# Routed FFNs: routing weights spread over the partitions by DMA from a DRAM scratch instead of by selection matmuls

## What was changed

The selection matrix, its two weight pieces and the selection matmuls are gone. VectorE writes the whole float32 weights beside their two parts into SC2, so that the same transpose brings them out; ScalarE copies these 16 rows to SBUF (SCX); SP stores them to a DRAM scratch and loads, for each pair of experts, 2 rows repeated 64 times each into one of three SBUF buffers of 128x512. Silu and Relu write back into the gate bank in place; VectorE multiplies the up bank by the spread buffer, and that product by the gate bank, both for the same block in turn (before, the second product ran one block later). In FFN2 the gate ring grows from two banks to four. A gate bank is free when h_ready is reached. SP's queue is shared by weight pieces and spread loads. In STEPS_AT the last routing step moves a block or two earlier in FFN0 and FFN2.

```diff
@@ STEPS_AT
-            8: {0: (0, 4), 1: (1, 5), 2: (11, 2), 3: (6, 3, 7), 4: (8,), 6: (9,), 7: (10,)},
+            8: {0: (0, 4), 1: (1, 5), 2: (11, 2), 3: (6, 3, 7), 4: (8,), 5: (9,), 6: (10,)},
             9: {0: (0, 4), 1: (5,), 2: (1,), 3: (6,), 5: (7, 11, 2, 8), 6: (9,), 7: (3, 10)},
-            16: {0: (0,), 1: (4,), 2: (1,), 3: (5,), 4: (11,), 5: (6,), 7: (7,), 8: (8,), 9: (2,), 10: (9,), 11: (3,), 14: (10,)},
+            16: {0: (0,), 1: (4,), 2: (1,), 3: (5,), 4: (11,), 5: (6,), 7: (7,), 8: (8,), 9: (2,), 10: (9,), 11: (3,), 12: (10,)},
@@ front_dve, step 9
                     i = nc.vector.tensor_tensor(cut_(sc2, k, 1), src_(k), cut_(sc2, k, 0), ALU.subtract)
+                whole = SC2[:, :, 2 * NH:3 * NH].rearrange("p t (e d) -> p t e d", d=D_)
+                for k in parts:
+                    i = nc.vector.tensor_copy(whole[:, k, :, 0] if D_ == 1 else whole[:, k.start, :, :], src_(k))
@@ front_act, step 10
                 a.wait_ge(weights_t, r + 1)
+                if r:
+                    a.wait_ge(rows_stored, 16 * r)
+                rows = slice(2 * NH, 3 * NH)
+                nc.scalar.activation(SCX[rows, :], R[rows, :], ACT.Copy).then_inc(weights_row, 1)
                 nc.scalar.activation(SCT[:, bass.ds(c % 2 * CH, CH)], R[:, :], ACT.Copy)\
                     .then_inc(weights_sb, 1)
@@ buffers
+        G4, Y2 = [G[0], G[1], SP[:, :], U[1]], [Y[:, :], U[0]]
+        SPB = [buf[0], buf[1], SPX[:, :]]
@@ ffn_first
-            if in_stage(f, c, b, 2):
-                pe.wait_ge(act_done, n - 1)
-            mm3(G[n % 2][:, :], wh(f.up, b * P), (chunk(XH, c, PAD), chunk(XL, c, PAD)), True, True)\
+            if deep_of(f):
+                if in_stage(f, c, b, 4):
+                    pe.wait_ge(h_ready, n - 3)
+                elif b >= 2:
+                    body_start(pe, f.tail, 0)
+            elif in_stage(f, c, b, 2):
+                pe.wait_ge(h_ready, n - 1)
+            mm3(first_bank(f, n)[:, :], wh(f.up, b * P), (chunk(XH, c, PAD), chunk(XL, c, PAD)), True, True)\
@@ ffn_activate
-                nc.scalar.activation(act_out(f, n), G[n % 2][:, :], ACT.Silu).then_inc(act_done, 1)
+                nc.scalar.activation(bank_, bank_, ACT.Silu).then_inc(act_done, 1)
...
-                nc.scalar.activation(act_out(f, n), G[n % 2][:, :], ACT.Relu, bias=raw("b1_2", b, 1))\
-                    .then_inc(act_done, 1)
+                nc.scalar.activation(bank_, bank_, ACT.Relu, bias=raw("b1_2", b, 1)).then_inc(act_done, 1)
@@ ffn_pe
-            def spread(c, b):
...
-                nc.tensor.matmul(spread_bank(f, c, b), WE[:, o:o + P], SCT[:, bass.ds(c % 2 * CH, CH)],
-                                 start=True, stop=True).then_inc(spread_full, 1)
...
-                for at_ in lagged(f, c, b, 1 if f.gate else 0):
-                    spread(*at_)
@@ ffn_dve
-                nc.vector.tensor_tensor(MO[n % 2], AO[n % 2], U[n % 2][:, :], ALU.mult).then_inc(mul_done, 1)
+                nc.vector.tensor_tensor(MO[n % 2], other, U[n % 2][:, :], ALU.mult).then_inc(mul_done, 1)
...
-                    nc.vector.tensor_tensor(hidden(f, n), src, spread_bank(f, c, b), ALU.mult).then_inc(h_ready, 1)
+                    other = MO[n % 2] if f.gate else spread_wait(v, f, c, b)
+                    nc.vector.tensor_tensor(hidden(f, n), other, first_bank(f, n)[:, :], ALU.mult).then_inc(h_ready, 1)
@@ SP
+            def spread(f, c, b):
+                g_ = spread_no(f, c, b)
+                if b == 0:
+                    r = f.router0 + c
+                    sp.wait_ge(weights_row, r + 1)
+                    sp.dma_start(rows_dram[r % 2 * NH:r % 2 * NH + NH, :], SCX[2 * NH:3 * NH, :]).then_inc(rows_stored, 16)
+                    sp.wait_ge(rows_stored, 16 * (r + 1))
...
+                if g_ >= 3:
+                    f2 = FFNS[(g_ - 3) // (8 * NC)]
+                    c2, s2 = divmod((g_ - 3) % (8 * NC), 8)
+                    n2 = block_no(f2, c2, s2 * f2.spread_every + f2.spread_every - 1)
+                    sp.wait_ge(h_ready if deep_of(f2) else mul_done, n2 + 1)
+                at_ = (f.router0 + c) % 2 * NH + 2 * (b // f.spread_every)
+                sp.dma_start(SPB[g_ % 3], bcast(rows_dram[at_:at_ + 2, :].unsqueeze(1), [2, P // 2, CH]))\
+                    .then_inc(spread_loaded[g_ % 3], 16)
```

More of the change, by code:

```diff
@@ L99, in pieces @@
         for name in names:
-            kind = "exact" if name in EXACT_AT else "split"
-            at, n = (EXACT_AT if kind == "exact" else SPLIT_AT)[name]
+            if name in EXACT_AT:
+                continue
+            kind = "split"
+            at, n = SPLIT_AT[name]
             for k in range(0, n, PIECE):
@@ L161, in build @@
         WL = sb("WL", [P, NSPLIT], F32R)
-        WE = sb("WE", [P, NEXACT], F32R)
+        SCX = sb("SCX", [P, CH])
+        SPX = sb("SPX", [P, CH])
         WR = sb("WR", [P, NRAW])
@@ L273, in build @@
         weights_sb = sem("weights_sb")
+        weights_row = sem("weights_row")
+        rows_stored = sem("rows_stored")
+        rows_dram = nc.dram_tensor("weight_rows", (2 * NH, CH), F32).ap()
         y_full = sem("y_full")
@@ L282, in build @@
         mul_done = sem("mul_done")
-        spread_full = sem("spread_full")
+        spread_loaded = [sem(f"spread_loaded{k}") for k in range(3)]
         act_done = sem("act_done")
@@ L810, in block_no @@
             return f.block0 + f.blocks * c + b
-        AO = [buf[0], buf[1]]
         MO = [buf[2], buf[3]]
@@ L818, in build, with first_bank, spread_no, spread_wait @@
         MADE_H, MADE_L = (w_[:, _end - 2 * CH:_end] for w_ in (WH, WL))
-        AO4, HO4 = [buf[k] for k in range(4)], [buf[4 + k] for k in range(4)]
+        HO4 = [buf[4 + k] for k in range(4)]
         HI4 = [rbuf[0][:, :], rbuf[1][:, :], MADE_H[:, 0:CH], MADE_H[:, CH:2 * CH]]
         LO4 = [rbuf[2][:, :], rbuf[3][:, :], MADE_L[:, 0:CH], MADE_L[:, CH:2 * CH]]
-        SP2, Y2 = [SP[:, :], U[1]], [Y[:, :], U[0]]
+        G4, Y2 = [G[0], G[1], SP[:, :], U[1]], [Y[:, :], U[0]]
+        SPB = [buf[0], buf[1], SPX[:, :]]
         def deep_of(f):
             return f is FFN2
-        def act_out(f, n):
-            return AO4[n % 4] if deep_of(f) else AO[n % 2]
+        def first_bank(f, n):
+            return G4[n % 4] if deep_of(f) else G[n % 2]
+        def spread_no(f, c, b):
+            return f.spread0 + f.spread * c + b // f.spread_every
+        def spread_wait(eng, f, c, b):
+            g_ = spread_no(f, c, b)
+            eng.wait_ge(spread_loaded[g_ % 3], 16 * (g_ // 3 + 1))
+            return SPB[g_ % 3]
         def hidden(f, n):
@@ L838, in parts @@
             return (HI4[n % 4], LO4[n % 4]) if deep_of(f) else (rbuf[n % 2][:, :], rbuf[2 + n % 2][:, :])
-        def spread_bank(f, c, b):
-            return SP2[b // f.spread_every % 2] if deep_of(f) else SP[:, :]
         def sum_bank(f, c):
@@ L898, in ffn_weights @@
                     pe.wait_ge(piece_ready, READY_AT[name])
-            pe.wait_ge(piece_ready, READY_AT["sel16"])
             if f.experts == 8:
@@ L919, in ffn_activate @@
             a.wait_ge(first_full, n + 1)
-            if f.gate:
-                if in_stage(f, c, b, 2):
-                    a.wait_ge(mul_done, n - 1)
-                nc.scalar.activation(act_out(f, n), G[n % 2][:, :], ACT.Silu).then_inc(act_done, 1)
-            else:
-                if in_stage(f, c, b, 4):
-                    a.wait_ge(h_ready, n - 3)
-                nc.scalar.activation(act_out(f, n), G[n % 2][:, :], ACT.Relu, bias=raw("b1_2", b, 1))\
-                    .then_inc(act_done, 1)
+            bank_ = first_bank(f, n)[:, :]
+            if b == f.plain_block:
+                a.wait_ge(h_ready, n - 1)
+                nc.scalar.activation(MO[n % 2], bank_, ACT.Silu).then_inc(act_done, 1)
+            elif f.gate:
+                nc.scalar.activation(bank_, bank_, ACT.Silu).then_inc(act_done, 1)
+            else:
+                nc.scalar.activation(bank_, bank_, ACT.Relu, bias=raw("b1_2", b, 1)).then_inc(act_done, 1)
         def taken_early(f, c, b):
@@ L975, in down @@
                     if f.experts == 8:
+                        pe.wait_ge(weights_sb, f.router0 + c + 1)
                         s = SCT[:, bass.ds(c % 2 * CH, CH)]
@@ L1002, in ffn_pe @@
                         pe.wait_ge(phase_weights, 2)
-                        pe.wait_ge(act_done, f.block0 + NC * f.blocks)
+                        pe.wait_ge(h_ready, f.block0 + NC * f.blocks - 2)
                         lin_phases(pe, 0)
@@ L1061, in gate @@
                 n = block_no(f, c, b)
-                v.wait_ge(act_done, n + 1)
                 v.wait_ge(second_full, n + 1)
@@ L1065, in gate @@
                     v.wait_ge(h_ready, n - 1)
-                nc.vector.tensor_tensor(MO[n % 2], AO[n % 2], U[n % 2][:, :], ALU.mult).then_inc(mul_done, 1)
+                if b == f.plain_block:
+                    v.wait_ge(act_done, n + 1)
+                    other = MO[n % 2]
```

(84 more changed lines are left out.)

## The program it belongs to

```
# FFN0: 16 experts of width 64, top 4 of softmax(x @ gate_w.T), renormalised
# FFN1: 16 experts of width 64, top 2 of sigmoid, times 2.5, plus one shared expert
act = silu(einsum('th,ehi->tei', x, w1)) * einsum('th,ehi->tei', x, w3)
out = einsum('teh,te->th', einsum('tei,eih->teh', act, w2), scores)
# FFN2: 8 experts of width 256, top 2 of softmax, relu
h   = relu(einsum('nd,edh->enh', x, W1) + b1)
out = einsum('end,ne->nd', einsum('enh,ehd->end', h, W2) + b2, comb)
```

## The kernel as it stood

| what | value |
|---|---|
| time, median of 2 runs | 818.06 us (816.05 to 820.07) |
| the profiled execution: its time, its span | 824.99 us, 823.2 us |
| busy in the span: PE, DVE, ACT, POOL | 719.4, 619.5, 530.9, 380.7 us |
| share of the chain that ended last: PE, DVE, POOL, ACT | 47%, 21%, 13%, 10% |
| mean granted TensorE clock | 0.929 |
| DMA traffic | 11.67 MB |

### Profiler output for the unedited kernel

How to read it: one execution, slowest core, us unless ns; L and a number is a source line. 1 busy time by engine, 2 the same in 40 slices (tenths; PEclk the granted TensorE clock), 3 DMA queues, 4 the chain that set the end, 5 groups by cost and what they waited for, 6 DMA issues and landing times.

```text
span 823.2 us, 12167 instructions
## 1 busy us (share of the span) xinstructions
PE 719.4 (87%) x4018; PEld 470.5 (57%) x4018; DVE 619.5 (75%) x1441; ACT 530.9 (64%) x834; POOL 380.7 (46%) x394
## 2 busy tenths in 40 slices
PE   3989899879888889999778999998899989998887
PEld 2767677545565468777556777763333333333666
DVE  6887876764656667877767779988988967886784
ACT  5355466855565465564636667777788777878675
POOL 5727755430523135545219987765233334421330
PEclk9989999975778599999869999999999999999999
DMA  4200000110101000000001000000000000000001
GB/s 143 79 13 18 14 16 14 42 27 14 27 14 33 1 2 1 0 1 1 0 1 39 1 2 0 1 1 0 1 1 1 1 0 1 1 1 1 2 0 52
DMA packets 9614, 11.67 MB, mean 14 GB/s; under 512 B 720, under 2 KB 5712, under 8 KB 9552
## 3 DMA queue, kind: packets, MB, share of 16 engines
q1 hardware_dynamic: 9552, 10.89, 4.6%
HBM read 9.84 MB, written 1.05 MB: 13 GB/s over the span
## 4 chain that ended last, share of the span: by engine, by line
PE 47%; DVE 21%; POOL 13%; ACT 10%; issue 9%; DMA 0%; DVEq 0%; ACTq 0%; POOLq 0%
POOL rbuf L1109 3%; PE up_banks L1417 3%; PE y_bank L767 3%; POOL WL L2350 2%; PE gate_banks L767 2%; PE gate_banks L769 2%; PE gate_banks L768 2%; PE y_bank L769 2%; DVE B L1929 2%; PE y_bank L768 2%; DVE B L1927 2%; PE up_banks L767 2%; POOL small L509 2%; PE up_banks L769 2%; PE up_banks L768 2%
## 5 line engine op out<-in xcount | busy, mean ns | idle before, releaser
L1109 POOL TENSOR_TENSOR rbuf<-B,rbuf 128x512 fp32r<-128x512 f32 x96 | 124.2, 1296 | 81.6 <-ACT rbuf L1025 80.9
L1066 DVE TENSOR_TENSOR B<-B,up_banks 128x512 f32<-128x512 f32 x68 | 46.5, 684 | 38.2 <-PE up_banks L769 21.8
L923 ACT ACTIVATE B<-gate_banks 128x512 f32<-128x512 f32 x68 | 40.5, 597 | 52.9 <-PE gate_banks L769 51.7
L1082 DVE TENSOR_TENSOR B<-B,spread_bank 128x512 f32<-128x512 f32 x96 | 64.8, 679 | 11.8 <-PE spread_bank L964 4.6
L1025 ACT ACTIVATE rbuf<-B 128x512 fp32r<-128x512 f32 x100 | 62.5, 625 | 13.9 <-DVE B L1082 11.0
L767 PE MATMUL gate_banks<-XH,WH 128*128 128x512 f32 x152 | 66.3, 437 | 0.0
L769 PE MATMUL gate_banks<-XH,WL 128*128 128x512 f32 x152 | 62.2, 409 | 0.0
L768 PE MATMUL gate_banks<-XL,WH 128*128 128x512 f32 x152 | 61.9, 407 | 0.0
L508 POOL TENSOR_SCALAR small<-small 128x4 f32<-128x4 f32 x32 | 8.4, 263 | 113.3 <-DVE small L398 112.9
L927 ACT ACTIVATE B<-gate_banks,WR 128x512 f32<-128x512 f32 x64 | 43.8, 686 | 22.3 <-PE gate_banks L769 21.8
L1939 ACT ACTIVATE B<-B,VEC 128x1024 f32<-128x1024 f32 x48 | 54.9, 1144 | 0.0
(11 more groups left out here) (381 smaller groups left out, 2187.0 us busy)
## 6 DMA issues: line engine op xcount, KB each, us to landing
STG<-in_w_split SPq DMA_DIRECT2D x27, 256.0 KB, 2.7
X<-in_x SPq DMA_DIRECT2D x4, 256.0 KB, 4.5
out<-X SPq DMA_DIRECT2D x4, 256.0 KB, 2.3
WR<-in_w_raw SPq DMA_DIRECT2D x1, 524.5 KB, 4.0
STG<-in_w_exact SPq DMA_DIRECT2D x2, 256.0 KB, 2.8
STG<-in_w_split SPq DMA_DIRECT2D x5, 64.0 KB, 1.9
STG<-in_w_split SPq DMA_DIRECT2D x1, 192.0 KB, 2.3
STG<-in_w_split SPq DMA_DIRECT2D x1, 128.0 KB, 2.1
```

What stands on the lines that cost most here:

```text
L923: nc.scalar.activation(act_out(f, n), G[n % 2][:, :], ACT.Silu).then_inc(act_done, 1)
L1066: nc.vector.tensor_tensor(MO[n % 2], AO[n % 2], U[n % 2][:, :], ALU.mult).then_inc(mul_done, 1)
L1082: nc.vector.tensor_tensor(hidden(f, n), src, spread_bank(f, c, b), ALU.mult).then_inc(h_ready, 1)
L1109: e_.tensor_tensor(lo, hidden(f, n), hi.bitcast(F32), ALU.subtract).then_inc(hl_ready, 1)
```

## Forecast, written ahead of the run

It took TensorE to set the pace in the three routed FFNs, VectorE and GpSimd close behind in the third. Gains of 9, 11 and 4 us less 5 us for cold starts gave -19 us, 818 to 799 us, range 786 to 814.

## Measured

The edit cost 29.8% of the run time.

The changed kernel took 1061.39 us (median, 1054.32 to 1069.13), the kernel before 817.36 us (812.98 to 828.93). The ratio is 1.298, 95% interval 1.292 to 1.304: 244 us slower.

A forecast was written before the change was run, and what follows sets the result against it.

The forecast's parts named there:

- Each spread load at 2.7 us, hidden behind two blocks of work: Routed FFNs: later spread loads take 2.7 us each, with two blocks' time and three buffers to hide them.
- The chunk's chain of copy, store and first load: Each chunk start: 0.63 + 1.9 + 2.7 = 5.2 us, hidden within a stage; cold starts of first and third FFN cost 5 us.
- strongest way to slower: All twelve chunk starts: chain stands open because VectorE delivers weights late, 62 us against a gain of 24, giving 856 us.
- The gain from the selection matmuls, 24 of 40 us of TensorE: Routed FFNs: removing 96 matmuls frees some 40 us of TensorE, gaining 9, 11 and 4 us by FFN.
- TensorE sets the pace: Three routed FFNs: TensorE, busy 87.32 of 95, 82.22 of 85 and 94.77 of 100 us, sets the pace in different degrees.
- the gate bank held longer: Routed FFNs: gate banks held until the second multiplication, or the next engine, end the gain; no separate size given.

## Review

### Why the prediction was wrong

The main cause of the slowdown is that every spread load ran on two of the 16 DMA engines. Its source is written as two rows by 64 repeats, so its outermost dimension has size 2. A load of 256 KB then takes 5.3 us of both engines, and the loads come one behind the other. A step of the routed FFNs that needs one (a block, or two in the third) takes 5.3 us at the median in all three, where it took 3.0, 2.9 and 4.0 us on average before. Three runs pin it. With each load cut into two DMAs whose outermost dimension is 64, same rows, same bytes, the kernel took 858.2 us instead of 1061.4. With these two DMAs but the 64 written as 2 x 32 it took 1085.1 us, and as 4 x 16 896.3 us (one run each, but the differences are far above the spread of 2% between runs of one kernel).

The packet records of the second FFN show the engines at work. In the changed kernel, and with 2 x 32, exactly two packets of 2 KB were under way in 85% of the time. With 4 x 16 exactly four were in 60% of it. With 64 none was in 46% of it, as the loads were done early. The Trainium skill states the rule, in "DMA: Bandwidth & Descriptors", section "Why a DMA increments its semaphore by 16 and not by 1": the number of engines is the largest up to 16 that divides the size of the slowest dimension (of those above 1) on both sides. By that rule it is 2 here, and the traces agree: the DMA share of the second FFN was 0.12 of 16 engines, 1.9 engines, against 0.25 with the outermost dimension 64.

Point by point:

- **Each spread load at 2.7 us, hidden behind two blocks of work: this is the step that failed most, about 203 of the 244 us.** The prediction took the price from the row of a weight load of the same 256 KB. That row is of a load with 128 partitions outermost on both sides. The size was the same, the shape was not, and only the latency was asked for, not how often the queue can deliver one. Two engines deliver one every 5.3 us where the FFNs want one every 3 to 4 us, and VectorE waited 279 us for them in the changed kernel. The 32 KB store of the weights, behind loads, also landed later: 3.4 us after its issue at the median, 1.6 us with the loads cut in two.
- **The chunk's chain of copy, store and first load: near in length, wrong in place.** It was summed at 5.2 us and said to start 6 us ahead of its use. With each load cut into two DMAs of 64 repeats it took 6.0 us from the start of the copy to the product at one chunk start of the first FFN. But VectorE was ready 2.9 us after the copy started, and waited about 3 us at each later chunk start of the first FFN and 2 us at each of the second. At the first chunk of the three FFNs it waited 6.6, 7.3 and 6.1 us. All together these are 37 us in ten waits; the kernel without any spread load had FFN stages 36 us shorter. The prediction gave 5 us to this. What it named as its strongest way to slower, the chain open at all twelve chunk starts for 62 us, came in part: ten of twelve, 37 us. Its 856 us for that case lie next to the 858.2 us by luck, as they have a gain of 24 us in them that did not come.
- **The gain from the selection matmuls, 24 of 40 us of TensorE: it was not there.** The prediction read TensorE busy for 82 of 85 us in the second FFN as "TensorE sets the pace", and took each matmul at its row's 0.43 us. The kernel before with 92 of its 96 selection matmuls left out took 821.3 us beside 820.9 us for the kernel before, ratio 1.002 (0.998 to 1.006). The second FFN was no shorter (101.5 us at a clock of 0.97 beside 97.6 at 1.00), nor the first (111.5 beside 111.3, both at 0.95). In three chunks of the second FFN TensorE waited 8.4 us for GpSimd's low parts and VectorE's routing steps, against 2.2 us before, which is about what 22 matmuls fewer give it. Which of the other engines sets the pace instead stays open. Matmuls in flow overlap in the trace: starts lie 0.23 us apart while each row says 0.40. So 96 of them were about 22 us of TensorE, not 40, and the busy share of a window hides gaps of up to 0.17 us behind each. Matmuls of the second FFN in the kernel before (start, us):

```profile
337.16 0.40 PE L964 MATMUL spread_bank<-SCT,WE 128*128 128x512 f32 x1
337.40 0.39 PE L767 MATMUL y_bank<-rbuf,WH 128*128 128x512 f32 x1
337.63 0.39 PE L768 MATMUL y_bank<-rbuf,WH 128*128 128x512 f32 x1
```

The Trainium skill says in "Perfetto Trace Analysis", section "Identifying the Most-Contended Engine", that the busy share of matmuls is no good measure of how close a kernel is to its limit, because pipelined instructions look smaller in the trace. This case agrees with the first part, with 97% busy and nothing gained. It differs on the second: here a row is longer (0.40 us) than the step from one matmul to the next (0.23 us).
- **The rest of the change is nearly free.** Products in the banks, the gate bank held longer, the in-order products of VectorE, the copies and stores, without any spread load: 826.9 us, ratio 1.005 (1.000 to 1.009). Whether these last 4 us, 7 at most, are the new order or nothing was not separated.

The sum of the measured parts: no gain from the matmuls, about 4 us for the new order, 31 to 38 us for loads at chunk starts even with 64 outermost (858.2 less 826.9 us, or the difference of the two ratios, as the two ran beside different runs of the kernel before), 203 us for the two engines. That is 238 to 245 us, and 244 were measured.

The lower TensorE clock of the changed kernel (0.75 in the first FFN, 0.95 before) goes with TensorE's waits and not ahead of them: with no spread load and the same held banks it was 0.97, so the longer hold on the banks did not lower it.

### What to carry to other kernels

Price a DMA by its shape, not by its bytes: look at the outermost dimension of both sides, and at how often a load is wanted, before taking a duration from another load's row. The two-row broadcast of this kernel was far cheaper written as one DMA for each row, with the 64 repeats outermost (858 us against 1061).

Before trading one engine's work for a transfer, take the work out alone and time it; here that one run (821 beside 821 us) shows that there was nothing to buy. A high busy share of TensorE is no proof, as the rows of overlapping matmuls (0.40 us each, 0.23 us apart) fill it.

A transfer chain (copy, store, load: 6.0 us here) that replaces a 0.4 us matmul has to start that much earlier at each point where its input is fresh; count the distance from the time of its last input, not in blocks.

### What the runs showed of the hardware

- A DMA's repeats written as 64, 4 x 16 or 2 x 32 (stride 0 in both) are the same copy and ran at 858, 896 and 1085 us for the whole kernel: a stride-0 dimension counts like any other in the split over engines.
- Two DMAs in flight one after the other with outermost size 2 shared the same two engines: 130 us for three chunks of FFN0 with two DMAs a block (repeats as 2 x 32) and 127 us with one, the DMA share 0.16 in both, and two packets under way in 85% of the second FFN in both.
- A 2 KB packet took 84 ns at the median in the changed kernel, where most read a row of DRAM that 64 packets read, and 84 ns in the kernel before, where most are of weight loads.
- ScalarE applying Silu in place in a PSUM bank took 0.58 us, against 0.60 us into SBUF.
